# Input and hidden products of a split-precision LSTM in two entries each, two helpers' jobs shared by two engines, and a later load of the biases

### What does this kernel compute?

```python
h = relu(einsum('ts,bsh->bth', adj, x @ Wg0 + bg0))
h = relu(einsum('ts,bsh->bth', adj, h @ Wg1 + bg1))
for p in range(1, 5):                    # windows of p positions
    nw = Tv // p
    wins = h[:, :nw * p, :].reshape(Bv * nw, p, Hd)
    last = lstm_last(Wih[p - 1], Whh[p - 1], bih[p - 1], bhh[p - 1], wins)
    idx = arange(nw) * p + (p - 1)
    h = h.at[:, idx, :].set(last.reshape(Bv, nw, Hd))
x = layernorm(x + h)
# scores = x Wq (x Wk)^T * scale + adj * alpha, masked where adj == 0
# y = softmax(scores) (x Wv) Wo + bo + x
# y = y + gamma * (adj @ y - y) for the rows whose sum of adj is over 0
x = layernorm(x + y)
```

### What does the change do?

- The products with the rest of the state (and of the hidden state) are taken out of IH and HH and become entries of their own in `PE_ORDER`, IR and HR, placed behind them, sometimes with other gates' products between. For steps behind the first, the input's rest stays inside IH. The number of matmuls is the same.
- The first group of 4 batches of the graph layers becomes two of 2 batches, so there are five groups. The parts in which x^T is loaded stay as they were.
- `wlo` (rest of the weights) and `xb` (x plus a bias row) may be done by VectorE or GpSimd, with a semaphore for each: VectorE takes wlo:4, wlo:6, xb:0 and xb:6.
- The load of the bias columns moves from the ScalarE queue at the start to the sync queue, behind the x^T parts and the first LSTM weights. gb, which reads it, moves behind l2:1 in DVE_ORDER.
- All four orders and the assignment of banks are written anew. MT goes from behind IHo:0 to behind IHi:5. In the normalisations, nm1:4 goes from GpSimd to ScalarE, and the orders among the pairs differ in places.

```diff
-GRAPH = [(0, 4), (4, 8), (8, 12), (12, 16)]
+GRAPH = [(0, 2), (2, 4), (4, 8), (8, 12), (12, 16)]
...
-FIRST_BATCHES = GRAPH[0][1] // 2
-X_PARTS = [(0, FIRST_BATCHES), (FIRST_BATCHES, GRAPH[0][1]), *GRAPH[1:]]
+X_PARTS = GRAPH
...
-XW:0 XW:1 AGG1:0 AGG1:1 HW:0 XW:2 HW:1 AGG2:0 XW:3 AGG2:1 AGG1:2 IHi:0 IHi:1 IHg:0 IHg:1 HW:2 IHo:1 AGG1:3 AGG2:2
-IHo:0 MT:0 HW:3 IHo:2 IHi:2 AGG2:3 IHg:2 FOLD:0 IHi:4 IHg:4 IHo:4 IHi:5 IHg:3 IHi:3 IHg:5 IHo:3 IHf:5 IHo:5 HHi:5
...
+XW:0 XW:1 AGG1:0 AGG1:1 XW:2 HW:0 HW:1 AGG1:2 AGG2:0 XW:3 HW:2 AGG2:1 AGG1:3 AGG2:2 IHi:0 IRi:0 IHo:0 IRo:0 IHo:1
+IRo:1 IHg:0 IRg:0 HW:3 XW:4 IHg:1 IRg:1 IHi:1 IRi:1 AGG1:4 AGG2:3 HW:4 IHi:2 IHg:2 IRg:2 IRi:2 IHo:2 IRo:2 AGG2:4
+IHg:4 IHi:4 IHo:3 IRg:4 IRi:4 IHg:3 IRg:3 IHi:3 IRi:3 IHo:4 IHf:5 IRo:4 IHi:5 MT:0 IHo:5 IRo:3 IHg:5 HHi:5 HHo:5 HHf:5
...
-gb:0 z1:0 z1:1 z2:0 z1:2 z2:1 l2:0 z1:3 l2:1 C:0 z2:2 C:1 mix:0 H:1 HI:1 l2:2 LO:1 z2:3 HI:0 H:0 mt:0 LO:0 mask:0
-fold:0 C:2 l2:3 C:4 H:2 HI:2 HI:4 H:4 C:3 LO:4 LO:2 HI:3 H:3 LO:3 TF:5 TI:5 C:5 HI:5 H:5 C:6 LO:5 H:6 HI:6 LO:6 C:8
...
+z1:0 z1:1 z1:2 z2:0 z2:1 l2:0 z1:3 z2:2 l2:1 gb:0 l2:2 wlo:4 C:0 wlo:6 z1:4 z2:3 H:0 HI:0 C:1 LO:0 l2:3 H:1 z2:4 HI:1
+C:2 LO:1 l2:4 HI:2 H:2 mix:0 LO:2 C:4 C:3 H:4 HI:4 mt:0 LO:4 H:3 mask:0 HI:3 LO:3 TF:5 TI:5 fold:0 C:5 C:6 HI:5 H:5
+HI:6 LO:5 H:6 LO:6 C:8 TF:7 TI:7 HI:8 C:7 H:8 LO:8 H:7 HI:7 LO:7 TI:9 TF:9 C:9 C:11 HI:9 H:9 LO:9 HI:11 H:11 LO:11
...
+ag1:6 xb:0 ep1:6 iv:1 y1:7 rf:1 sc:2 y1:4 mx:2 y2:1 st1:7 st2:1 ag1:7 iv:3 ep1:7 sc:0 rf:3 mx:0 xb:6 ag2:1 st1:4 y2:3
+sc:6 ag1:4 mx:6 ep1:4 st2:3 iv:2 ag2:3 rf:2 ep2:3 sc:5 ep2:1 iv:0 mx:5 rf:0 y2:2 sc:7 st2:2 mx:7 ag2:2 iv:6 y2:0 rf:6
...
-wlo:0 wlo:1 wlo:2 wlo:3 wlo:5 wlo:6 one:0 wlo:4 rs1:1 xb:1 rs1:3 rs1:0 nm1:0 rs1:2 xb:0 nm1:2 xb:3 xb:2 rs1:5 rs1:6
-nm1:6 xb:5 xb:6 rs1:7 rs2:1 xb:7 rs1:4 nm1:4 xb:4 rs2:0 nm2:0 rs2:3 rs2:2 nm2:2 rs2:6 nm2:6 rs2:5 rs2:7 rs2:4 nm2:4
...
+wlo:0 wlo:1 wlo:2 wlo:3 wlo:5 one:0 rs1:1 rs1:3 xb:1 rs1:2 rs1:0 nm1:2 nm1:0 xb:2 xb:3 rs1:5 rs1:6 nm1:6 xb:5 rs1:7
+xb:7 rs1:4 rs2:3 xb:4 rs2:1 rs2:2 rs2:0 nm2:2 nm2:0 rs2:6 nm2:6 rs2:7 rs2:5 rs2:4 nm2:4
...
-SHARED = {"nm1": ("DVE", "POOL", "ACT"), "nm2": ("DVE", "POOL", "ACT"), "LO": ("DVE", "POOL")}
+SHARED = {"nm1": ("DVE", "POOL", "ACT"), "nm2": ("DVE", "POOL", "ACT"), "LO": ("DVE", "POOL"), "wlo": ("DVE", "POOL"),
+          "xb": ("DVE", "POOL")}
...
+INPUT_RESTS = ("IRi", "IRf", "IRg", "IRo")
+HIDDEN_RESTS = ("HRi", "HRf", "HRg", "HRo")
...
-        gate = INPUT_STAGES.index(name)
-        BANK_USES.append((GATE_STAGES[gate], n))
-        if first_step(n):
-            TURNS.setdefault(GATE_PRODUCTS[gate], []).append(n)
-    elif name in HIDDEN_STAGES:
-        TURNS.setdefault(GATE_PRODUCTS[HIDDEN_STAGES.index(name)], []).append(n)
-    elif name != "WARM":
+        BANK_USES.append((GATE_STAGES[INPUT_STAGES.index(name)], n))
+    elif name in INPUT_RESTS:
+        TURNS.setdefault(GATE_PRODUCTS[INPUT_RESTS.index(name)], []).append(n)
+    elif name in HIDDEN_RESTS:
+        TURNS.setdefault(GATE_PRODUCTS[HIDDEN_RESTS.index(name)], []).append(n)
+    elif name not in HIDDEN_STAGES:
         BANK_USES.append((name, n))
...
             load_weights(ih_loaded, raw_ih, wih_t, 1, 1)
+            sp.dma_start(columns_sb[:], columns).then_inc(columns_loaded, 16)
             for p in range(2, MAX_SKIP + 1):
                 load_weights(ih_loaded, raw_ih, wih_t, p, 1)
...
-            act.dma_start(columns_sb[:], columns).then_inc(columns_loaded, 16)
...
+                if stage == "wlo":
+                    loaded, raw, parts, a, b = WEIGHTS[n]
+                    dve.wait_ge(loaded, 16)
+                    dve.wait_ge(done["whi"], nth("whi", n))
+                    return tt(parts[1][:, a:b], raw[:, a:b], f32(parts[0][:, a:b]), ALU.subtract)
+                if stage == "xb":
+                    group = ATTEND[n]
+                    dve.wait_ge(done[by("nm1", n)], nth(by("nm1", n), n))
+                    if opens_on("xb_DVE", n):
+                        dve.wait_ge(done["fold"], nth("fold", 0))
+                    return tt(by_batch(cols(biased, group)), by_batch(cols(x1, group)), spread(shift_rows[:], group),
+                              ALU.add)
...
-                pe.wait_ge(done["wlo"], nth("wlo", weights_of(p)[0]))
+                pe.wait_ge(done[by("wlo", weights_of(p)[0])], nth(by("wlo", weights_of(p)[0]), weights_of(p)[0]))
                 if p == 1:
                     pe.wait_ge(done["h2"], nth("h2", *graph_groups))
                 elif s == 0:
                     pe.wait_ge(done["HI"], nth("HI", *sources(k)))
                 mm(dst, hi, rounded, True, False)
                 mm(dst, lo, rounded, False, False)
+                if s > 0:
+                    mm(dst, hi, rest, False, False)
+
+            def input_rest(k, gate):
+
+                p, _, _ = LSTM[k]
+                group = lstm_group(k)
+                graph_groups = [c for c, (a, b) in enumerate(GRAPH) if a < group[1] and group[0] < b]
+                at = ((p - 1) * 4 + gate) * 128
                 if p == 1:
                     pe.wait_ge(done["l2"], nth("l2", *graph_groups))
-                elif s == 0:
+                else:
                     for source in sources(k):
                         pe.wait_ge(done[by("LO", source)], nth(by("LO", source), source))
-                return mm(dst, hi, rest, False, first_step(k))
+                return mm(gate_psum(k, gate), wih[0][:, at:at + 128], window(state[1], k), False, True)
 
             def hidden_product(k, gate):
 
                 p, c, s = LSTM[k]
                 last = LSTM.index((p, c, s - 1))
-                rounded, rest = [at_group(t, k, T // 2) for t in hidden]
                 hi, lo = gate_weights(k, gate, whh)
                 dst = gate_psum(k, gate)
-                pe.wait_ge(done["wlo"], nth("wlo", weights_of(p)[1]))
+                rounded = at_group(hidden[0], k, T // 2)
+                pe.wait_ge(done[by("wlo", weights_of(p)[1])], nth(by("wlo", weights_of(p)[1]), weights_of(p)[1]))
                 pe.wait_ge(done["HI"], nth("HI", last))
                 mm(dst, hi, rounded, False, False)
                 mm(dst, lo, rounded, False, False)
+
+            def hidden_rest(k, gate):
+
+                p, c, s = LSTM[k]
+                last = LSTM.index((p, c, s - 1))
+                hi, _ = gate_weights(k, gate, whh)
                 pe.wait_ge(done[by("LO", last)], nth(by("LO", last), last))
-                return mm(dst, hi, rest, False, True)
+                return mm(gate_psum(k, gate), hi, at_group(hidden[1], k, T // 2), False, True)
 
             pe.wait_ge(done["zeros"], 1)
             for i in range(N_WARM):
                 mm(bank[N_BANKS - 1][:], zeros[:, 0:128], zeros[:], True, True)
             for stage, n in jobs(PE_ORDER):
                 if stage in INPUT_STAGES:
-                    gate = INPUT_STAGES.index(stage)
-                    ins = input_product(n, gate)
-                    if first_step(n):
-                        ins.then_inc(done[GATE_PRODUCTS[gate]], 1)
+                    input_product(n, INPUT_STAGES.index(stage))
                 elif stage in HIDDEN_STAGES:
-                    gate = HIDDEN_STAGES.index(stage)
-                    hidden_product(n, gate).then_inc(done[GATE_PRODUCTS[gate]], 1)
+                    hidden_product(n, HIDDEN_STAGES.index(stage))
+                elif stage in INPUT_RESTS:
+                    gate = INPUT_RESTS.index(stage)
+                    input_rest(n, gate).then_inc(done[GATE_PRODUCTS[gate]], 1)
+                elif stage in HIDDEN_RESTS:
+                    gate = HIDDEN_RESTS.index(stage)
+                    hidden_rest(n, gate).then_inc(done[GATE_PRODUCTS[gate]], 1)
...
```

More of the change, by code:

```diff
@@ new lines @@
+IRo:1 IHg:0 IRg:0 HW:3 XW:4 IHg:1 IRg:1 IHi:1 IRi:1 AGG1:4 AGG2:3 HW:4 IHi:2 IHg:2 IRg:2 IRi:2 IHo:2 IRo:2 AGG2:4
+IHg:4 IHi:4 IHo:3 IRg:4 IRi:4 IHg:3 IRg:3 IHi:3 IRi:3 IHo:4 IHf:5 IRo:4 IHi:5 MT:0 IHo:5 IRo:3 IHg:5 HHi:5 HHo:5 HHf:5
+HRo:5 HRi:5 HRf:5 HHg:5 HRg:5 FOLD:0 IHi:6 IHg:6 IRg:6 IRi:6 IHo:6 IHo:7 IRo:6 IHg:7 IHi:7 IHg:8 IHi:8 IHf:7 HHf:7
+IRg:8 IRi:8 HHg:7 HHo:7 HHi:7 HRi:7 HRg:7 HRf:7 HRo:7 IHo:8 IHo:9 IRo:8 IHi:9 IHg:9 IHf:9 IHi:10 HHo:9 IHf:10 IHo:10
+HHi:9 HRi:9 HRo:9 HHg:9 HRg:9 HHf:9 HRf:9 IHi:11 IHg:11 IRg:11 IRi:11 IHo:11 IHi:12 IHg:12 IHf:12 IRo:11 IHg:10 HHi:10
@@ new lines @@
+HHg:10 HHf:10 HRi:10 HRf:10 HHg:12 HRg:10 HHo:10 HRo:10 HRg:12 HHf:12 HRf:12 HHi:12 HRi:12 IHo:12 HHo:12 IHo:13 HRo:12
+IHg:13 IHi:13 IHf:13 IHg:14 IHo:14 IHi:14 IRi:14 IRo:14 IRg:14 IHi:15 HHo:13 HHf:13 HHg:13 HRo:13 IHg:15 HRf:13 HRg:13
+HHi:13 HRi:13 IHf:15 HHf:15 HHi:15 HRi:15 HHg:15 HRg:15 HRf:15 IHo:15 IHf:16 HHo:15 HRo:15 IHg:16 IHi:16 IHo:16 IHi:17
+IHo:17 IHi:18 IHg:18 IRg:18 IRi:18 HHi:16 HHg:16 HHf:16 HRi:16 HRf:16 HRg:16 IHg:17 IHo:18 IHf:19 IRo:18 IHg:19 IHi:19
+HHo:16 HRo:16 IHf:17 HHf:19 HHi:19 HHg:19 HRg:19 HRi:19 HRf:19 HHf:17 HHi:17 HHg:17 HRg:17 HRi:17 HHo:17 HRf:17 HRo:17
@@ new lines @@
```

(55 more changed lines are left out.)

### Where does the old version spend its time?

How to read it: one execution, slowest core, us unless ns; L and a number is a source line. 1 busy time by engine, 2 the same in 40 slices (tenths; PEclk the granted TensorE clock), 3 DMA queues, 4 the chain that set the end, 5 groups by cost and what they waited for, 6 DMA issues and landing times.

```text
span 121.6 us, 2264 instructions; the slowest of 8 cores (119.8 to 121.6 us)
## 1 busy us (share of the span) xinstructions
PE 107.8 (89%) x703; PEld 95.5 (79%) x703; DVE 95.6 (79%) x322; ACT 80.6 (66%) x180; POOL 35.3 (29%) x61
## 2 busy tenths in 40 slices
PE   6969999799999999999999999997789999997600
PEld 2569989589888889999999999996777898984300
DVE  0232636999999798897988889899959999999740
ACT  4005389577877958857958857838698789884050
POOL 0002288431000000000000000002995876855770
PEclk9999999999999999999999999999999999999755
...
GB/s 76 220 309 243 310 316 134 0 0 0 3 0 0 8 0 0 0 0 5 0 0 0 0 0 5 0 0 0 0 5 3 0 3 0 49 43 76 56 43 89
DMA packets 3612, 6.07 MB, mean 50 GB/s; under 512 B 528, under 2 KB 2064, under 8 KB 3472
## 3 DMA queue, kind: packets, MB, share of 16 engines
...
## 4 chain that ended last, share of the span: by engine, by line
PE 53%; DVE 23%; ACT 6%; POOL 6%; DMA 4%; issue 3%; SPq 1%; POOLq 0%
PE bank L708 52%; DMA weight_xT_sb<-weight_x_t 4%; ACT gate L553 4%; DVE stats L388 4%; POOL rstd L474 3%; DVE h1T L696 3%; DVE cell L638 2%; DVE x L663 2%; DVE h1T L675 2%; DVE exp_bias L685 2%; DVE y L700 2%; POOL x L487 2%; DVE moments L391 2%; DVE rstd L396 1%; DVE minus_mean L394 1%
## 5 line engine op out<-in xcount | busy, mean ns | idle before, releaser
L553 ACT ACTIVATE gate<-bank,gate_bias 128x256 f32<-128x256 f32 (+2 forms) x78 | 40.3, 566 | 11.0 <-PE bank L708 10.9
L474 POOL TENSOR_TENSOR rstd<-rstd,neg_half 128x2 f32<-128x2 f32 x16 | 11.2, 700 | 62.4 <-DVE rstd L396 62.3
L708 PE MATMUL bank<-state_hi,wih_hi 128*128 128x256 f32 (+2 forms) x78 | 26.5, 339 | 0.0
L708 PE MATMUL bank<-state_hi,wih_lo 128*128 128x256 f32 (+2 forms) x78 | 25.7, 330 | 0.0
L708 PE MATMUL bank<-state_lo,wih_hi 128*128 128x256 f32 (+2 forms) x78 | 25.7, 329 | 0.0
L708 PEld LDWEIGHTS bank<-state_lo,wih_hi 128*128 128x128 f32 x78 | 14.7, 188 | 1.2
L708 PEld LDWEIGHTS bank<-state_hi,wih_hi 128*128 128x128 f32 x78 | 14.7, 189 | 0.9
L708 PEld LDWEIGHTS bank<-state_hi,wih_lo 128*128 128x128 f32 x78 | 14.7, 189 | 0.9
L708 PE MATMUL bank<-hidden_hi,whh_hi 128*128 128x256 f32 (+2 forms) x48 | 15.3, 320 | 0.0
L708 PE MATMUL bank<-hidden_lo,whh_hi 128*128 128x256 f32 (+2 forms) x48 | 15.1, 314 | 0.0
L708 PE MATMUL bank<-hidden_hi,whh_lo 128*128 128x256 f32 (+2 forms) x48 | 14.9, 311 | 0.0
...
## 6 DMA issues: line engine op xcount, KB each, us to landing
...
```

Source lines behind the costliest of these rows:

```text
L474: ins = tt(columns_of, columns_of, neg_half[:, 0:b - a], ALU.pow)
L553: act.activation(gate_tile(n, gate), gate_psum(n, gate), ACT.Tanh, bias=gate_bias[:, w:w + 1], scale=(1.0 if gate == GG else 0.5) * (1.0 i ...
L708: return nc.tensor.matmul(dst, lhsT, rhs, start=start, stop=stop)
```

### What were the times without the change?

| | |
|---|---|
| time, median of 3 runs | 124.2 us (123.21 to 125.27) |
| the profiled execution: time | 123.35 us |
| the profiled execution: span of the slowest core | 121.6 us |
| spans of the 8 cores | 119.8 to 121.6 us |
| PE matmul busy | 107.8 us, 89% |
| VectorE (DVE) busy | 95.6 us, 79% |
| ScalarE (ACT) busy | 80.6 us, 66% |
| GpSimd (POOL) busy | 35.3 us, 29% |
| chain that ended last, by engine | PE 53%, DVE 23%, ACT 6%, POOL 6%, DMA 4% |

### What was expected?

TensorE was taken to bound the kernel from about 7 to 80 us, VectorE behind that. Gains of 1.0 + 1.0 - 0.65 = 1.35 us plus 0.25 gave 1.6 us off 124.2: 122.6 us, range 120.6 to 124.6.

### Faster or slower?

Change in run time: -1.3%.

| | before | after |
|---|---|---|
| time, median of 20 runs each | 124.44 us | 122.42 us |
| ratio, with its 95% interval | 1 | 0.9871 (0.984 to 0.9901) |
| profiled execution: time | 123.35 us | 122.45 us |
| profiled execution: span of the slowest core | 121.6 us | 120.6 us |
| PE busy | 107.8 us | 107.7 us |

The kernel is 1.3% faster, 1.6 us of 124.4. The ratio leaves out the executions in which one die ran slower at a lower granted clock; the medians, 2.0 us apart, take in all.

What follows compares the result with a forecast made beforehand.

Steps and rivals of the forecast that it cites:

- The total: Whole kernel: 1.6 us off 124.2 us, predicted at 122.6 us.
- What bounds the kernel: TensorE from about 7 to 80 us, VectorE behind that; no matmul is taken away, so only gaps can close.
- The second gap: TensorE at 21 to 27 us, idle 0.47 and 0.49 us: later MT and held-back rests save up to 1.0 us.
- those two jobs: wlo:4 and wlo:6 on VectorE: about 0.7 us each, falling where VectorE waits or just ahead of the first cells.
- The first gap: TensorE's 1.24 us wait at the start for x^T's third part: AGG1:0 and AGG1:1 fill most, 1.0 us saved.
- "Later rests bring nothing" behind 30 us: Between the gaps TensorE was already full, so later products with the rests bring nothing there.
- xb (x plus a bias row) for two pairs on VectorE: Last stage: VectorE pays for xb:0 and xb:6, 0.65 us for both.
- The later load of the bias columns: The columns land later than before but well before the first gate.
- From 80 to 90 us: TensorE has another 1.80 us idle there; the new order may win or lose some, counted as 0.25 us gained.

### Why was the prediction right in size, and where its steps were not?

The main cause: TensorE, which is full from 32 to 78 us in both kernels, no longer stands idle for about 1 us between 12 and 32 us. Its idle time there fell from 0.97 to 0.27 us in the mean of the cores, with none on four of the eight. Nothing between there and the last hidden state takes that back: VectorE ends it at 90.18 us in the mean of the cores where it was 91.18, and the kernel went from 124.4 to 122.4 us (ratio 0.9871, 0.984 to 0.9901). That such a microsecond reaches the end was shown with one pair: in the new order with the old four groups, the kernel with 1.00 us idle there had a ratio of 0.9987, and with gb (the sum of the bias columns) moved ahead of GpSimd's work, which left 0.06 us idle, 0.9895.

- *The total.* 1.6 us off 124.2 was predicted. The ratio gives 1.6 us off 124.4 (1.2 to 2.0).
- *What bounds the kernel.* That only gaps could be closed held: TensorE's busy time is 107.7 us where it was 107.8.
- *The second gap, up to 1.0 us.* The size held: 0.7 us in the mean, all of it on four of eight cores. The prediction gave two reasons: MT, the transposition of the mixing matrix, comes later, and the products with the rests can be held back. Both are borne out in the new order. The wait at MT was 0.79 us on every core; now the matrix is ready 1.3 us before MT, and nothing waits. And with each rest's product put directly behind its gate's first two, TensorE waited 0.73 us for a rest in this stretch, on every core. What the prediction did not say is that MT has to move further than the matrix does: with the mixing jobs alone moved later in the old order the kernel was 2.6% slower (ratio 1.026), and TensorE waited 1.25 us for the matrix at the new place.
- *The hold, a mechanism that the prediction did not have.* GpSimd's weight subtractions held two of VectorE's cell operations (1.73 and 1.34 us for 0.68) and one state operation (1.17 us). The change gives two of these subtractions to VectorE, and both cells then take 0.68 us. The prediction priced those two jobs at 0.7 us each and left them out of its sum; they took 1.34 and 0.68 us, as the first is now held itself. What they cost and what they free are about equal on VectorE. Whether giving them over, made alone in the old order, would close the gap was not tried, so the hold's share in the gap is open. That a hold of this kind can cost the whole kernel a microsecond is what the pair above shows.
- *The first gap, 1.0 us.* Too large. The work did move ahead of the third part of x^T, but the sum took one core's wait of 1.24 us for all, and the other cores had 0.0 to 0.8 us. In the mean TensorE is at the same amount of work 0.1 to 0.2 us earlier (its 17th matmul starts at 7.44 against 7.63 us, its 73rd at 13.94 against 14.05). With four groups and the early gb put back, the changed kernel still had 0.9895 against 0.9871: 0.3 us between them, but the intervals (0.9837 to 0.9954 and 0.984 to 0.9901) overlap, so that anything from nothing to about a microsecond can hang on the split. On the kernel before, the start alone gave 0.9931, about 0.85 us with an interval of 0.3 to 1.5.
- *"Later rests bring nothing" behind 30 us.* True for the net, as neither kernel idles from 32 to 78 us, but wrong about their part. With the rests put back beside the other products at their first place the changed kernel lost 7.4%, at the place of the rests 2.6%, as TensorE then waits for VectorE's rests. The separate entries are what the new order stands on.
- *xb (x plus a bias row) for two pairs on VectorE, a cost of 0.65 us.* A cost is there, but smaller. VectorE has 0.6 us more to do behind the last hidden state. With the two jobs given back to GpSimd the last matmul came 0.28 us sooner behind it (23.66 us for 23.94, on every core); in the time itself these runs show no difference (0.9887).
- *The later load of the bias columns.* No effect, as said: with the load back on the ScalarE queue the ratio was 0.9852.
- *From 80 to 90 us, a gain of 0.25 us.* TensorE idles 0.14 us less there, but the last stage as a whole is longer: from the end of the last hidden state to the end of the last matmul it takes 23.94 us on every core, where it took 23.24 us on seven of eight. Of these 0.7 us, 0.28 are xb; the rest must lie in the other changes of the last stage, which no run took apart. Up to the very end 0.25 us of it are left.

So the total was in part luck. In the two traced executions, in the mean of the cores, the start brought 0.1 to 0.2 us for the 1.0 predicted, the stretch from there to the last hidden state 0.9 us for 1.0, and the last stage cost 0.25 us for 0.4. That is 0.74 us (spans of 120.83 and 120.09 us), less than half of the 1.6 predicted, and of the 1.6 measured. Over 15 and 17 executions, which were not on the same chips, the mean span fell by 1.1 us (120.95 to 119.83). What brings the rest of the time is open; the time is that of the slowest core, and the start of each core depends on when its loads land.
